# An LSTM step on one Trainium2 core: the next step's gate inputs copied between g and o of each half, and the second half's o product ahead of its i and f products

## The chip, the core and the metric

The kernel runs on one core of a Trainium2 chip. A core has several engines, each with an instruction stream of its own: TensorE (PE) multiplies matrices, VectorE (DVE) and ScalarE (ACT) work element by element, GpSimd (POOL) here gathers rows and adds, SyncE (SP) issues DMA transfers. They wait for each other through semaphores. SBUF is the on-chip memory, PSUM the eight banks into which TensorE writes. The metric is device time in microseconds (us) of the whole program, lower is better.

## The reference, cut to what matters

A graph step and a recurrent step, both on 6250 rows of 256 features. The first adds to each row a weighted sum of its neighbours' projected rows:

```python
x = x + _L0_gnn_ref(_layernorm(x, axis=-1), edge_index, edge_weight, L0_gnn_W_weight, L0_gnn_W_bias)
x = x + _L0_ffn_ref(_layernorm(x, axis=-1)[None], L0_ffn_W_ih, L0_ffn_W_hh, L0_ffn_b_ih, L0_ffn_b_hh, ...)[0]
```

The second is an LSTM with 256 hidden values over the 6250 rows in sequence, and a few cheap terms on its output:

```python
def step(carry, xp):
    h, c = carry
    gates = xp + h @ W_hh.T
    i, f, g, o = jnp.split(gates, 4, axis=-1)
    c = jax.nn.sigmoid(f) * c + jax.nn.sigmoid(i) * jnp.tanh(g)
    h = jax.nn.sigmoid(o) * jnp.tanh(c)
    return ((h, c), h)
...
logits = jnp.einsum('bth,lh->btl', lstm_out, W_lin) + b_lin
g = jax.lax.stop_gradient(jnp.argmax(logits, axis=-1).astype(lstm_out.dtype))[..., None]
w = g * lstm_out
inc = jnp.cumsum(w, axis=1)
prefix = inc - w
suffix = inc[:, -1:, :] - inc
return 2.0 * lstm_out + prefix * fw_att + suffix * bw_att
```

## The kernel before

The 6250 rows are cut into 125 segments of 50 (SEGS, SEGL), and all segments take their LSTM steps together: one step handles 125 columns. A segment's true start state is not known, so 64 steps of warming up (WARM) come first, and then 50 that are kept: 114 steps, numbered by u. Steps 0 to 49 run inside the stage that gathers the graph's rows (`place`). Steps 50 to 113 are the plain steps, with nothing of the graph left beside them: steps 50 to 63 are warm ones, steps 64 to 113 ("far" in the code) also give output. A loop on each engine runs two of them per turn (q = 0 and 1); the branch back stands between an odd and the next even step.

A step's state is two halves x = 0 and 1 of 128 hidden values each, with one chunk k of h for each. TensorE (`recur`, L1679) makes 16 products of 128x128 weights with 128x125 values in float32: for each chunk k of h, each half x and each gate c (0 is g, 1 is i, 2 is f, 3 is o). A product is two matmul passes in the trace, so a step is 32 passes of L1676. The gate inputs (the x part, computed earlier, stored in DRAM and loaded again by SP into `taken_in`) are put into the PSUM banks by ScalarE before the products are added on top: this is called seeding. A step needs a bank for i, f and o of each half (`gates_home`) and half a bank for each half's g (`cell_home`), and two sets of these take turns by the parity of the step.

The order of work is the order in the code; each engine waits only where the code says so. TensorE begins a step with a wait for all of its seeds: `seeded_g`, `seeded[0]`, `seeded[1]`, and for `h_r[0]`. Then come the six products of chunk 0 that go into the first bank and part of the second; then, behind `h_r[1]`, chunk 1 for the first half: i, f (then `if_r[0]`), g (`g_r[0]`). Two more of chunk 0. Then o of the first half, behind `a_if[0]`, and i and f of the second half (`if_r[1]`), g of the second half, in far steps two products of 129 columns that turn an earlier h back by segment (L1707, L1708, `turn_back`), and, behind `a_if[1]`, o of the second half. Such a wait for `a_if` keeps TensorE out of a bank that ScalarE reads.

ScalarE (`step`, L719) does per half: sigmoid of i and f (L698), tanh of g (L701), sigmoid of o (L704), tanh of c (L717). After both halves `seed_loaded` (L682) seeds step u + 2 in one block: g of both halves (L687, 250 columns), then i, f, o of each half (L691, 375 columns each). VectorE (`chain`, L1236) does per half f times c (L1221), i times tanh g (L1223), their sum, the new c (L1229), and o times tanh c, the new h (L1234), then in far steps the output's terms (L1353 to L1358), from which GpSimd sums on. SP (`load_gate_input`, L433) loads the gate inputs of step u once both halves of step u - 2 are seeded.

Of the kernel before, what the change touches and what calls it, by code (L numbers as in the profile page):

```python
# [58 lines left out]
def build(nc, A, out, slow_sweeps=SEGS, tol=TOL):  # L59
# [13 lines left out]
    with ExitStack() as ctx:  # L73
# [226 lines left out]
        o_r = [sem(f"gate_o_ready{x}") for x in range(2)]  # L300
# [288 lines left out]
        def _(act):  # L589
# [91 lines left out]

            def seed_loaded(u, pair, q, w, extra=0):  # L682
                act.wait_ge(xp_l[q], pair * 16 - (SEGL // 2 * 16 - 16))
                for x in range(2):
                    act.wait_ge(a_o[x], u - 1)
                given = taken_in[q].rearrange("p (x c) k -> p x c k", x=2)
                nc.scalar.copy(cell_home(q)[:, 0:2 * SEGS].rearrange("p (x k) -> p x k", x=2),  # L687
                               given[:, :, 0, w:w + SEGS]).then_inc(seeded_g, 1)
                for x in range(2):
                    act.wait_ge(h_r[x], u + extra)  # L690
                    nc.scalar.copy(gates_home(q, x)[:, SEGS:4 * SEGS].rearrange("p (c k) -> p c k", c=3),  # L691
                                   given[:, x, 1:4, w:w + SEGS]).then_inc(seeded[x], 1)

            def gates_apart(u, q, x, far):
                g = gates_home(q, x)
                i_f, o_g = homes(x, q, far)
                act.wait_ge(if_r[x], u - (SEGL - 1))
                nc.scalar.activation(i_f, g[:, SEGS:3 * SEGS].rearrange("p (c k) -> p c k", c=2),  # L698
                                     ACT.Sigmoid).then_inc(a_if[x], 1)
                act.wait_ge(g_r[x], u + 1)  # L700
                nc.scalar.activation(act_g[:, x, :], cell_home(q)[:, x * SEGS:(x + 1) * SEGS], ACT.Tanh  # L701
                                     ).then_inc(a_g[x], 1)
                act.wait_ge(o_r[x], u - (SEGL - 1))
                nc.scalar.activation(o_g, g[:, 3 * SEGS:4 * SEGS], ACT.Sigmoid).then_inc(a_o[x], 1)  # L704
# [14 lines left out]
            def step(u, q, far=False):  # L719
                for x in range(2):  # L720
                    gates_apart(u, q, x, far)
                    tanh_c(u, q, x)
# [49 lines left out]
            seed_loaded(SEGL + 1, SEGL // 2, 1, 1)  # L772
            with act.Fori(SEGL // 2, (WARM - 2) // 2) as it:
                for q in range(2):
                    step(it * 2 + q, q)
                    seed_loaded(it * 2 + (q + 2), it + 1, q, 1)
            for q in range(2):
                step(WARM - 2 + q, q)
                seed_loaded(WARM + q, WARM // 2, q, 2)
            with act.Fori(WARM // 2, STEPS // 2 - 1) as it:  # L780
                for q in range(2):
                    step(it * 2 + q, q, far=True)
                    seed_loaded(it * 2 + (q + 2), it + 1, q, 2)
            for q in range(2):
                step(STEPS - 2 + q, q, far=True)
            act.wait_ge(flg, 1)
            ok = act.value_load(flag[0:1, 0:1], min_val=0, max_val=1)
            with act.If(ok == 0):
# [7 lines left out]
                with act.Fori(0, slow_sweeps) as sweep:  # L796
                    u0, m0 = sweep * SEGL + STEPS, sweep * (SEGL // 2) + STEPS // 2
                    for q in range(2):
                        seed_loaded(u0 + q, m0, q, 2, sweep)
                    act.sem_inc(ago, 1)  # L800
                    with act.Fori(0, SEGL // 2 - 1) as it:
                        u, m = sweep * SEGL + it * 2 + STEPS, sweep * (SEGL // 2) + it + STEPS // 2
                        for q in range(2):
                            step(u + q, q, far=True)
                            seed_loaded(u + (q + 2), m + 1, q, 2, sweep + 1)
                    for q in range(2):
                        step(u0 + (SEGL - 2 + q), q, far=True)
# [668 lines left out]
        def _(pe):  # L1476
# [201 lines left out]
            def recur(u, q, extra=0, back_of=None):  # L1678
# [15 lines left out]
                apart(q, 1, 0, 3).then_inc(o_r[0], 1)  # L1694
                apart(q, 1, 1, 1)
                apart(q, 1, 1, 2).then_inc(if_r[1], 1)
# [4 lines left out]
                pe.wait_ge(a_if[1], u + 1)  # L1701
                apart(q, 1, 1, 3).then_inc(o_r[1], 1)
# [179 lines left out]
```

## Time and profile before

| what | value |
|---|---|
| time, median of 3 runs | 1748.91 us (1748.7 to 1750.14) |
| the profiled execution's own time | 1747.33 us |
| its span, first to last instruction | 1745.4 us |
| TensorE busy | 1452.2 us (83%) |
| VectorE busy | 1361.0 us (78%) |
| GpSimd busy | 1170.4 us (67%) |
| ScalarE busy | 553.8 us (32%) |
| chain that ended last | PE 33%, POOL 26%, DVE 20%, issue 17% |
| matmuls of the plain steps (L1676) | 2048 passes, 257.9 us busy |

The span is first to last instruction of one execution; 1.9 us of its time lie around it. Busy shares are averages over stages with different limits: the plain steps are only the last sixth of the span, from 1428 to about 1710 us, and what a change there is worth has to be read there. The chain that ended last is followed back from the last instruction to whatever released each piece of work; "issue" is time in which an engine waited for nothing that the profile shows. A matmul's end is modelled, about 0.17 us behind the start of the one that follows, so TensorE's start times are the ones to calculate with.

### The profile page before, as it was taken

The numbers are of one execution on the slowest core, as the hardware profiler recorded it, in microseconds if no ns is written. First come the engines' busy times: TensorE is split into PE (matmuls) and PEld (weight loads), VectorE is DVE, ScalarE is ACT, GpSimd is POOL, SyncE is SP. The second block draws the span as 40 slices with busy tenths as digits, with TensorE's granted clock in tenths as the row PEclk, the third lists the DMA queues.
The fourth block names the chain that finished last, engine by engine and source line by source line (L and its number), as shares of the span: only waits on it lengthen the run. The fifth ranks groups of instructions, "written<-read, shape, count | busy, mean of one in ns | idle before, by whom it ended". The sixth has DMA issues, their size and how long they took to land.

```text
span 1745.4 us, 35743 instructions
## 1 busy us (share of the span) xinstructions
PE 1452.2 (83%) x9419; PEld 1234.1 (71%) x9419; DVE 1361.0 (78%) x4075; ACT 553.8 (32%) x1902; POOL 1170.4 (67%) x1235
## 2 busy tenths in 40 slices
PE   6488758787877678898998998988988989999992
PEld 3258646666666536777777777777777778999992
DVE  8999789999999766677777777777777754666666
ACT  1131100000000002333333333333333357777771
POOL 0337867777777477777777777777777720588883
PEclk9799979899999867999999999999999999999996
DMA  8111233334333233444444444444444433333334
GB/s 224 28 48 27 55 97 88 84 88 140 88 90 89 70 100 118 139 141 138 141 140 140 139 130 140 140 140 139 141 139 140 137 132 118 120 119 119 119 107 148
DMA packets 71694, 202.43 MB, mean 116 GB/s; under 512 B 22785, under 2 KB 25046, under 8 KB 70773
## 3 DMA queue, kind: packets, MB, share of 16 engines
q0 software_dynamic: 48048, 116.84, 24.6%
q1 hardware_dynamic: 23600, 85.04, 14.7%
q8 instruction: 20, 0.33, 0.1%
q14 instruction: 26, 0.21, 0.0%
HBM read 160.49 MB, written 41.17 MB: 116 GB/s over the span
## 4 chain that ended last, share of the span: by engine, by line
PE 33%; POOL 26%; DVE 20%; issue 17%; DVEq 1%; ACT 1%; DMA 1%; POOLq 0%; SPq 0%; ACTq 0%
POOL big_a L547 26%; PE bank L1676 13%; PE bank L1601 6%; PE bank L1568 6%; DVE big_a L1027 5%; PE bank L1644 5%; DVE big_a L1023 2%; PE bank L1663 1%; DVE big_c L1025 1%; DVE listed L966 1%; DVE w_ih L966 1%; PE bank L1670 1%; DVE big_b L1082 1%; DVE big_c L1076 1%; DVE stats L939 1%
## 5 line engine op out<-in xcount | busy, mean ns | idle before, releaser
L547 POOL DMA_INDIRECT big_a<-support_scratch,stg_g x636 | 607.6, 955 | 200.2 <-issue 192.2
L1644 PE MATMUL bank<-big_a,big_c 128*125 128x256 f32 x1272 | 407.7, 412 | 81.4 <-issue 49.3
L1082 DVE TENSOR_TENSOR big_b<-big_b,bank 125x256 f32 x881 | 365.9, 415 | 79.4 <-PE bank L1644 63.3
L1076 DVE TENSOR_SCALAR big_c<-consts_sb,listed 128x125 f32<-128x125 f32 x881 | 319.8, 364 | 74.7 <-PE bank L1644 62.0
L1644 PEld LDWEIGHTS bank<-big_a,big_c 128*125 128x125 f32 x1272 | 200.6, 195 | 163.4 <-DVE big_c L1076 101.2
L520 POOL DMA_INDIRECT big_a<-support_scratch,stg_g x245 | 233.5, 953 | 88.1 <-issue 71.3
L1676 PE MATMUL bank<-big_c 128*128 128x125 f32 x2048 | 257.9, 282 | 11.0 <-issue 5.3
L1676 PEld LDWEIGHTS bank<-big_c 128*128 128x128 f32 x2048 | 240.9, 191 | 20.9 <-issue 11.4
L1601 PE MATMUL bank<-big_a,big_c 128*125 128x256 f32 x490 | 151.3, 446 | 89.5 <-DVE big_b L1082 78.0
L1663 PEld LDWEIGHTS bank<-xt,w_ih 128*128 128x128 f32 x1600 | 211.3, 193 | 15.6 <-ACT xt L601 3.5
L1670 PEld LDWEIGHTS bank<-big_c 128*128 128x128 f32 x1600 | 210.3, 192 | 10.7
L1663 PE MATMUL bank<-xt,w_ih 128*128 128x125 f32 x1600 | 212.4, 276 | 2.7 <-ACT xt L601 2.6
L1670 PE MATMUL bank<-big_c 128*128 128x125 f32 x1600 | 210.7, 275 | 0.0
L1568 PEld LDWEIGHTS bank<-big_a,big_c 125*128 125x128 f32 x1600 | 195.1, 201 | 18.0 <-DVE big_a L1027 14.6
L1568 PE MATMUL bank<-big_a,big_c 125*128 125x128 f32 x1600 | 195.2, 283 | 11.5 <-DVE big_a L1027 11.5
L1601 PEld LDWEIGHTS bank<-big_a,big_c 128*125 128x125 f32 x490 | 93.3, 212 | 136.3 <-DVE big_c L1076 92.5
L671 ACT ACTIVATE pr<-bank,gate_bias 128x125 f32<-128x125 f32 x400 | 113.0, 366 | 67.8 <-PE bank L1663 66.9
L627 ACT CAST stg_g<-listed 128x12 uint32 (+4 forms) x84 | 15.8, 190 | 354.3 <-PE bank L1601 279.6
L717 ACT ACTIVATE big_c<-big_c 128x125 f32<-128x125 f32 x228 | 70.3, 308 | 173.1 <-DVE big_c L1229 165.6
L562 POOL TENSOR_TENSOR listed<-listed 125x256 f32<-125x256 f32 x50 | 36.3, 726 | 116.7 <-DVE listed L1358 116.5
L710 ACT ACTIVATE big_c<-bank 128x250 f32<-128x250 f32 x100 | 37.9, 379 | 222.3 <-PE bank L1670 222.3
L500 POOL TENSOR_TENSOR pr<-pr,b_gnn 125x256 f32<-125x256 f32 x50 | 75.0, 1517 | 31.2 <-ACT pr L612 30.5
(244 smaller groups left out, 1866.6 us busy)
## 6 DMA issues: line engine op xcount, KB each, us to landing
big_c<-gate_input_scratch SPq DMA_DIRECT2D x64, 508.0 KB, 3.3
gate_input_scratch<-pr SPq DMA_DIRECT2D x50, 508.0 KB
big_a<-support_scratch,stg_g POOLq DMA_INDIRECT x881, 2.8
support_scratch<-pr SPq DMA_DIRECT2D x12, 448.0 KB
big_b<-in_x SPq DMA_DIRECT2D x2, 1904.0 KB
out<-big_a SPq DMA_DIRECT2D x2, 1456.0 KB
big_b<-in_x SPq DMA_DIRECT2D x1, 1792.0 KB
out<-big_a SPq DMA_DIRECT2D x1, 1344.0 KB
```

The lines of the kernel that those rows point to most:

```text
L520: pool.indirect_dma_start(out=ring[:, s, :], out_offset=None, in_=sup_d, in_offset=bass.IndirectOffsetOnAxis(ap=stg_g[:, q, j:j + 1], axis ...
L547: pool.indirect_dma_start(out=ring[:, s, :], out_offset=None, in_=sup_d, in_offset=bass.IndirectOffsetOnAxis(ap=stg_g[:, q, n:n + 1], axis ...
L671: ins = nc.scalar.activation(gate_in[q][:, 4 * x + c, 2:XW], bank[2 + x][:, c * SEGS:(c + 1) * SEGS], ACT.Identity, bias=bias[:, 4 * x + c ...
L1027: V.tensor_tensor(col_v[:, q], col_h.rearrange("p c (o n) -> p c o n", o=1).broadcast_to([EP, CC, 2, NPOS]), given[:, 0:2, :].rearrange("p ...
L1076: V.tensor_scalar(oneh[:, s % HOTS, 0:SEGS], iota[:, 0:SEGS], src_of[:, ds(t, 1)], w_of[:, ds(t, 1)], ALU.is_equal, ALU.mult).then_inc(oh_ ...
L1082: V.tensor_tensor(at, at, bank[4 + s % PSR][0:SEGS, 0:D], ALU.add).then_inc(added, 1)
L1568: ins = mm(bank[b][:, 0:2 * NPOS], slot_h[:, q, c, :], col_v[:, q, c, :, :].rearrange("p v n -> p (v n)"), start=q == 0 and c == 0, stop=q ...
L1601: mm(bank[4 + s % PSR][0:SEGS, 0:D], oneh[:, s % HOTS, 0:SEGS], ring[:, s % RING, :], start=True, stop=True).then_inc(prod, 1)
L1644: mm(bank[4 + s % PSR][0:SEGS, 0:D], oneh[:, s % HOTS, 0:SEGS], ring[:, s, :], start=True, stop=True).then_inc(prod, 1)
L1663: ins = mm(bank[2 + x][:, c * SEGS:(c + 1) * SEGS], w_ih[:, k, g:g + P], xt[:, q, k, 0:SEGS], start=k == 0, stop=k == 1)
L1670: return mm(bank[b + x][:, c * SEGS:(c + 1) * SEGS], w_hh[:, k, g:g + P], h_s[:, q, k, :], start=False, stop=True, skip_group_check=True)
L1676: return mm(home, w_hh[:, k, g:g + P], h_s[:, q, k, :], start=False, stop=True, skip_group_check=True)
```

## The change

Two things in the plain steps. On TensorE the second half's o product (chunk 1) moves from the end of the step, behind its wait for `a_if[1]`, to directly ahead of the second half's i and f products; that wait and the semaphore `o_r[1]` go. On ScalarE `seed_loaded` behind a step goes; in its place `seed_gates` for the first half and `seed_cells` for g of both halves stand between tanh of g and sigmoid of o of the first half, and `seed_gates` for the second half between these of the second. What they seed is the next step, u + 1, where the block seeded step u + 2; the seed of step 51 ahead of step 50 goes as well. The number of instructions stays but for those waits.

```diff
--- before.py
+++ after.py
@@ -297,7 +297,7 @@
         seeded_g = sem("cell_gates_seeded")
         g_r = [sem(f"gates_ready{x}") for x in range(2)]
         if_r = [sem(f"gates_i_f_ready{x}") for x in range(2)]
-        o_r = [sem(f"gate_o_ready{x}") for x in range(2)]
+        o_r = sem("first_gate_o_ready")
         a_if = [sem(f"act_i_f_done{x}") for x in range(2)]
         a_g = [sem(f"tanh_g_done{x}") for x in range(2)]
         a_o = [sem(f"act_o_done{x}") for x in range(2)]
@@ -679,29 +679,40 @@
                 nc.scalar.copy(bank[b + x][:, 0:4 * SEGS].rearrange("p (c k) -> p c k", c=4),
                                home[q][:, 4 * x:4 * x + 4, w:w + SEGS]).then_inc(seeded[x], 1)
 
+            def seed_gates(u, q, x, w, extra=0):
+                act.wait_ge(a_o[x], u - 1)
+                act.wait_ge(h_r[x], u + extra)
+                nc.scalar.copy(gates_home(q, x)[:, SEGS:4 * SEGS].rearrange("p (c k) -> p c k", c=3),
+                               taken_in[q][:, 4 * x + 1:4 * x + 4, w:w + SEGS]).then_inc(seeded[x], 1)
+
+            def seed_cells(q, w):
+                nc.scalar.copy(cell_home(q)[:, 0:2 * SEGS].rearrange("p (x k) -> p x k", x=2),
+                               taken_in[q].rearrange("p (x c) k -> p x c k", x=2)[:, :, 0, w:w + SEGS]
+                               ).then_inc(seeded_g, 1)
+
+            def taken(pair, q):
+                act.wait_ge(xp_l[q], pair * 16 - (SEGL // 2 * 16 - 16))
+
             def seed_loaded(u, pair, q, w, extra=0):
-                act.wait_ge(xp_l[q], pair * 16 - (SEGL // 2 * 16 - 16))
+                taken(pair, q)
+                seed_cells(q, w)
                 for x in range(2):
-                    act.wait_ge(a_o[x], u - 1)
-                given = taken_in[q].rearrange("p (x c) k -> p x c k", x=2)
-                nc.scalar.copy(cell_home(q)[:, 0:2 * SEGS].rearrange("p (x k) -> p x k", x=2),
-                               given[:, :, 0, w:w + SEGS]).then_inc(seeded_g, 1)
-                for x in range(2):
-                    act.wait_ge(h_r[x], u + extra)
-                    nc.scalar.copy(gates_home(q, x)[:, SEGS:4 * SEGS].rearrange("p (c k) -> p c k", c=3),
-                                   given[:, x, 1:4, w:w + SEGS]).then_inc(seeded[x], 1)
-
-            def gates_apart(u, q, x, far):
-                g = gates_home(q, x)
+                    seed_gates(u, q, x, w, extra)
+
+            def i_f_and_g(u, q, x, far):
                 i_f, o_g = homes(x, q, far)
                 act.wait_ge(if_r[x], u - (SEGL - 1))
-                nc.scalar.activation(i_f, g[:, SEGS:3 * SEGS].rearrange("p (c k) -> p c k", c=2),
+                nc.scalar.activation(i_f, gates_home(q, x)[:, SEGS:3 * SEGS].rearrange("p (c k) -> p c k", c=2),
                                      ACT.Sigmoid).then_inc(a_if[x], 1)
                 act.wait_ge(g_r[x], u + 1)
                 nc.scalar.activation(act_g[:, x, :], cell_home(q)[:, x * SEGS:(x + 1) * SEGS], ACT.Tanh
                                      ).then_inc(a_g[x], 1)
-                act.wait_ge(o_r[x], u - (SEGL - 1))
-                nc.scalar.activation(o_g, g[:, 3 * SEGS:4 * SEGS], ACT.Sigmoid).then_inc(a_o[x], 1)
+
+            def gate_o(u, q, x, far):
+                i_f, o_g = homes(x, q, far)
+                if x == 0:
+                    act.wait_ge(o_r, u - (SEGL - 1))
+                nc.scalar.activation(o_g, gates_home(q, x)[:, 3 * SEGS:4 * SEGS], ACT.Sigmoid).then_inc(a_o[x], 1)
 
             def gates(u, q, x):
                 g = bank[x]
@@ -716,10 +727,19 @@
                 act.wait_ge(c_r[x], u + 1)
                 nc.scalar.activation(act_c[:, x, :], c_s[:, 1 - q, x, :], ACT.Tanh).then_inc(a_c[x], 1)
 
-            def step(u, q, far=False):
-                for x in range(2):
-                    gates_apart(u, q, x, far)
-                    tanh_c(u, q, x)
+            def step(u, q, far, pair=None, w=2, extra=0):
+                i_f_and_g(u, q, 0, far)
+                if pair is not None:
+                    taken(pair, 1 - q)
+                    seed_gates(u + 1, 1 - q, 0, w, extra)
+                    seed_cells(1 - q, w)
+                gate_o(u, q, 0, far)
+                tanh_c(u, q, 0)
+                i_f_and_g(u, q, 1, far)
+                if pair is not None:
+                    seed_gates(u + 1, 1 - q, 1, w, extra)
+                gate_o(u, q, 1, far)
+                tanh_c(u, q, 1)
 
             def take_and_seed(u, q, w):
                 for x in range(2):
@@ -769,20 +789,16 @@
             for x in range(2):
                 gates(SEGL - 1, 1, x)
                 tanh_c(SEGL - 1, 1, x)
-            seed_loaded(SEGL + 1, SEGL // 2, 1, 1)
             with act.Fori(SEGL // 2, (WARM - 2) // 2) as it:
                 for q in range(2):
-                    step(it * 2 + q, q)
-                    seed_loaded(it * 2 + (q + 2), it + 1, q, 1)
-            for q in range(2):
-                step(WARM - 2 + q, q)
-                seed_loaded(WARM + q, WARM // 2, q, 2)
+                    step(it * 2 + q, q, False, it + q, 1)
+            step(WARM - 2, 0, False, WARM // 2 - 1, 1)
+            step(WARM - 1, 1, False, WARM // 2)
             with act.Fori(WARM // 2, STEPS // 2 - 1) as it:
                 for q in range(2):
-                    step(it * 2 + q, q, far=True)
-                    seed_loaded(it * 2 + (q + 2), it + 1, q, 2)
-            for q in range(2):
-                step(STEPS - 2 + q, q, far=True)
+                    step(it * 2 + q, q, True, it + q)
+            step(STEPS - 2, 0, True, STEPS // 2 - 1)
+            step(STEPS - 1, 1, True)
             act.wait_ge(flg, 1)
             ok = act.value_load(flag[0:1, 0:1], min_val=0, max_val=1)
             with act.If(ok == 0):
...
@@ -1691,15 +1705,14 @@
                 for c in (2, 3):
                     apart(q, 0, 1, c)
                 pe.wait_ge(a_if[0], u + 1)
-                apart(q, 1, 0, 3).then_inc(o_r[0], 1)
-                apart(q, 1, 1, 1)
-                apart(q, 1, 1, 2).then_inc(if_r[1], 1)
+                apart(q, 1, 0, 3).then_inc(o_r, 1)
+                for c in (3, 1, 2):
+                    ins = apart(q, 1, 1, c)
+                ins.then_inc(if_r[1], 1)
                 pe.wait_ge(a_g[0], u + 1)
                 apart(q, 1, 1, 0).then_inc(g_r[1], 1)
                 if back_of is not None:
                     turn_back(back_of, q)
-                pe.wait_ge(a_if[1], u + 1)
-                apart(q, 1, 1, 3).then_inc(o_r[1], 1)
 
             def turn_back(n, q):
                 if not isinstance(n, int) or n > 0:
```

ScalarE in the loop of far steps, an even step and its seeding, as it stood before (L698 is sigmoid of i and f, L701 tanh of g, L704 sigmoid of o, L717 tanh of c, L687 and L691 the seeding copies):

```order
L701 ACTIVATE big_c<-bank 128x125 [waits gates_ready0]
L704 ACTIVATE bank<-bank 128x125 [waits gate_o_ready0]
L717 ACTIVATE big_c<-big_c 128x125 [waits c_ready0]
L698 ACTIVATE bank<-bank 128x250 [waits gates_i_f_ready1]
L701 ACTIVATE big_c<-bank 128x125 [waits gates_ready1]
L704 ACTIVATE bank<-bank 128x125 [waits gate_o_ready1]
L717 ACTIVATE big_c<-big_c 128x125 [waits c_ready1]
L683 ISA
L687 COPY bank<-big_c 128x250 [waits act_o_done1,act_o_done0,gate_input_loaded0]
L690 REGISTER_ALU
L691 COPY bank<-big_c 128x375 [waits h_ready0]
L691 COPY bank<-big_c 128x375 [waits h_ready1]
```

The same place now (L705 is sigmoid of i and f, L708 tanh of g, L685 `seed_gates`, L689 `seed_cells`, L715 sigmoid of o, L728 tanh of c):

```order
L708 ACTIVATE big_c<-bank 128x125 [waits gates_ready0]
L694 ISA
L685 COPY bank<-big_c 128x375 [waits h_ready0,act_o_done0,gate_input_loaded1]
L689 COPY bank<-big_c 128x250
L715 ACTIVATE bank<-bank 128x125 [waits first_gate_o_ready]
L728 ACTIVATE big_c<-big_c 128x125 [waits c_ready0]
L705 ACTIVATE bank<-bank 128x250 [waits gates_i_f_ready1]
L708 ACTIVATE big_c<-bank 128x125 [waits gates_ready1]
L685 COPY bank<-big_c 128x375 [waits h_ready1,act_o_done1]
L715 ACTIVATE bank<-bank 128x125
L728 ACTIVATE big_c<-big_c 128x125 [waits c_ready1]
```

The three copies stand in three places inside the step instead of behind it, and read the other parity's input (`gate_input_loaded1`).

TensorE in the same loop, one even step, before (L1676 is `apart`, L1707 and L1708 `turn_back`):

```order
L1681 REGISTER_ALU [waits cell_gates_seeded]
L1676 MATMUL bank<-big_c 128x125 [waits h_ready0,gates_seeded1,gates_seeded0]
L1676 MATMUL bank<-big_c 128x125 x5
L1676 MATMUL bank<-big_c 128x125 [waits h_ready1]
L1676 MATMUL bank<-big_c 128x125 x4
L1676 MATMUL bank<-big_c 128x125 [waits act_i_f_done0]
L1676 MATMUL bank<-big_c 128x125 x2
L1676 MATMUL bank<-big_c 128x125 [waits tanh_g_done0]
L1706 REGISTER_ALU
L1707 MATMUL bank<-big_c 125x129 [waits output_terms_ready]
L1708 MATMUL bank<-big_c 125x129
L1676 MATMUL bank<-big_c 128x125 [waits act_i_f_done1]
```

And now (L1690 is `apart`, L1720 the first of `turn_back`):

```order
L1695 REGISTER_ALU [waits cell_gates_seeded]
L1690 MATMUL bank<-big_c 128x125 [waits h_ready0,gates_seeded1,gates_seeded0]
L1690 MATMUL bank<-big_c 128x125 x5
L1690 MATMUL bank<-big_c 128x125 [waits h_ready1]
L1690 MATMUL bank<-big_c 128x125 x4
L1690 MATMUL bank<-big_c 128x125 [waits act_i_f_done0]
L1690 MATMUL bank<-big_c 128x125 x3
L1690 MATMUL bank<-big_c 128x125 [waits tanh_g_done0]
L1719 REGISTER_ALU
L1720 MATMUL bank<-big_c 125x129 [waits output_terms_ready]
```

The product that waited for `act_i_f_done1` has moved up among the three behind `act_i_f_done0`; the first product of the step waits for both halves' seeds in either kernel.

## Rows read from the trace of the kernel before

**Rows 1.** Busy time by stretch: ten warm steps, then 44 far steps.
```profile
core 0: us, PE busy (x) PEld busy (x) DVE busy (x) ACT busy (x) POOL busy (x), PEclk, DMA share, GB/s
1437.02:1481.27 44.25, 40.36 (x320) 37.68 (x321) 21.11 (x81) 32.10 (x111) 0.00 (x0) 1.00 0.37 117
1507.25:1701.55 194.30, 190.30 (x1584) 184.92 (x1585) 129.56 (x485) 141.30 (x485) 156.22 (x221) 1.00 0.36 115
```
**Rows 2.** Chain that ended last, shares in the window 1604 to 1614 us.
```profile
by line: PE bank L1676 90.1%; PE bank L1707 4.5%; PE bank L1708 4.4%; issue 3.6%
```
**Rows 3.** Instructions in time, an even far step: start us, us, engine, line, passes merged.
```profile
1603.67 0.49 PE L1676 MATMUL bank<-big_c 128*128 128x125 f32 x2
...
1604.34 3.63 PE L1676 MATMUL bank<-big_c 128*128 128x125 f32 x30 [0.18 <-issue]
...
1606.39 0.36 ACT L698 ACTIVATE bank<-bank 128x250 f32<-128x250 f32 x1 [0.53 <-PE bank L1676]
1606.67 0.27 ACT L701 ACTIVATE big_c<-bank 128x125 f32<-128x125 f32 x1
...
1607.31 0.29 DVE L1229 TENSOR_TENSOR big_c<-bank,big_c 128x125 f32<-128x125 f32 x1
1607.33 0.26 ACT L704 ACTIVATE bank<-bank 128x125 f32<-128x125 f32 x1 [0.39 <-PE bank L1676]
...
1607.63 0.31 ACT L717 ACTIVATE big_c<-big_c 128x125 f32<-128x125 f32 x1
...
1607.80 0.39 PE L1707 MATMUL bank<-big_c 128*125 128x129 f32 x2
1607.84 0.36 ACT L698 ACTIVATE bank<-bank 128x250 f32<-128x250 f32 x1
...
1608.03 0.38 PE L1708 MATMUL bank<-big_c 128*125 128x129 f32 x2
1608.14 0.26 ACT L701 ACTIVATE big_c<-bank 128x125 f32<-128x125 f32 x1
...
1608.26 3.96 PE L1676 MATMUL bank<-big_c 128*128 128x125 f32 x32
...
1609.29 0.36 ACT L687 COPY bank<-big_c 128x250 f32<-128x250 f32 x1
1609.42 0.29 DVE L1234 TENSOR_TENSOR big_c<-bank,big_c 128x125 f32<-128x125 f32 x1 [0.37 <-ACT big_c L717]
1609.59 0.87 ACT L691 COPY bank<-big_c 128x375 f32<-128x375 f32 x2
```
**Rows 4.** The same view in warm steps, TensorE's matmuls and one weight load.
```profile
1437.02 3.65 PE L1676 MATMUL bank<-big_c 128*128 128x125 f32 x30 [0.19 <-issue]
1440.96 3.94 PE L1676 MATMUL bank<-big_c 128*128 128x125 f32 x32 [0.30 <-ACT big_c L698]
1445.20 0.49 PE L1676 MATMUL bank<-big_c 128*128 128x125 f32 x2 [0.30 <-ACT big_c L698]
...
1485.21 3.75 PEld L1676 LDWEIGHTS bank<-big_c 128*128 128x128 f32 x32 [0.48 <-ACT big_c L698]
```
**Rows 5.** First products of step 50; last product of step 112 and step 113.
```profile
1428.11 3.69 PE L1676 MATMUL bank<-big_c 128*128 128x125 f32 x30 [1.25 <-DVE big_c L1234]
...
1705.47 3.96 PE L1676 MATMUL bank<-big_c 128*128 128x125 f32 x32
```
**Rows 6.** The same view: ScalarE's g and o back to back, in an earlier step.
```profile
1415.66 0.27 ACT L712 ACTIVATE big_c<-bank 128x125 f32<-128x125 f32 x1
1415.81 0.28 ACT L713 ACTIVATE big_c<-bank 128x125 f32<-128x125 f32 x1
```
**Rows 7.** One line's instructions, min/median/max: ScalarE's 375-column copies, SP's loads.
```profile
L691 ACT COPY bank<-big_c x116: 460/463/469, 1446.5 to 1698.4; 128x375 f32<-128x375 f32 x116
...
DMA to landing us min/median/max: 3.1/3.3/5.9
```
**Rows 8.** Busy time by stretch, columns as rows 1: a stretch with lower clock.
```profile
262.00:306.00 44.00, 35.58 (x217) 30.03 (x218) 43.59 (x76) 2.00 (x11) 33.89 (x33) 0.92 0.35 89
```

More of the change, by code:

```diff
@@ L797, in _ @@
                     u0, m0 = sweep * SEGL + STEPS, sweep * (SEGL // 2) + STEPS // 2
-                    for q in range(2):
-                        seed_loaded(u0 + q, m0, q, 2, sweep)
+                    seed_loaded(u0, m0, 0, 2, sweep)
                     act.sem_inc(ago, 1)
@@ L803, in _ @@
                         for q in range(2):
[L804 to L807, printed above, removed]
+                            step(u + q, q, True, m + q, 2, sweep + 1)
+                    step(u0 + (SEGL - 2), 0, True, m0 + (SEGL // 2 - 1), 2, sweep + 1)
+                    step(u0 + (SEGL - 1), 1, True)
         @block.vector
```

## The prediction

> **What bounds the kernel now.** I read the busy time by stretch first. In the ten warm steps TensorE is busy 40.36 of 44.25 us, in the 44 far steps 190.30 of 194.30; a warm step takes 44.25 / 10 = 4.425 us, a far one 194.30 / 44 = 4.416, at full granted clock (1.00) [rows 1]. ScalarE, the engine with the moved work, is busy 32.10 / 10 = 3.2 us of a step [rows 1]. So TensorE bounds the plain steps nearly alone, and ScalarE has 1.2 us of room in a step. Next the chain of waits in the window of two far steps: products and turn-backs are 99% of it, and the rest "issue", the loop's branch; no ScalarE piece [rows 2]. The reader is to see that nothing waits for the seeding copies now.
>
> Then the instructions in time. I call the start of a step's first product 0. In the even far step that is 1604.34; 30 passes take until 1607.80, 3.46 / 30 = 0.1153 us each, a product (two passes) 0.231 [rows 3]. Sigmoid of i, f of the first half starts at 2.05 (1606.39), 0.20 behind the end of the eighth product; tanh g at 2.33, the new c at 2.97, tanh c at 3.29, i, f of the second half at 3.50, its tanh g at 3.80 [rows 3]. The last product (o of the second half) waits for that second i, f, and starts at 3.92, when the turn-back (1607.80 to 1608.26, 0.46) is just over: the wait costs a far step next to nothing [rows 3]. In warm steps, which have no turn-back, it shows: 0.30 idle by modelled ends before the last product [rows 4]. The block of copies starts at 1609.29, behind the step, and seeds a step two ahead, whose products begin 3.9 us later: 1604.34 + 2 x 4.416 = 1613.17, against 1609.59 + 0.87 = 1610.46 for the end of the copies, 2.7 us in hand [rows 3].
>
> **The change part by part.** (1) The o product moves up. TensorE's work stays at 16 products; the wait for the second half's i, f goes. If nothing else came, a warm step would be 16 x 0.231 = 3.69 us, and 0.44 more where the loop branches (last product at 1603.67, next step's first at 1604.34: 0.67 less one product of 0.23 [rows 3]), 3.91 on average; a far one 3.69 + 0.46 = 4.15, with the branch 4.37. (2) For that the second half's i, f are ready one product later. They are released behind the fifteenth product: 15 x 0.231 + 0.20 = 3.66 in place of 3.50.
>
> (3) First half, ScalarE: i, f at 2.05, tanh g at 2.33 as before, then the two copies ahead of sigmoid o. A start to the next start is less than a duration: 0.30 for the 250-column copy (1609.29 to 1609.59), 0.87 - 0.46 = 0.41 for a 375-column one [rows 3, 7]. What follows a tanh g at once is not to be seen in the plain steps, as o waits there. Bounds: 0.15, a 125-column g and o back to back [rows 6], and 0.27, no overlap at all; I take 0.17, as L717 of 0.31 and L698 of 0.36 are also followed 0.06 to 0.10 before their end [rows 3]. So the first copy starts at 2.50, g's at 2.91, o at 3.21, tanh c at about 3.38 (before 3.29), and ScalarE is free for the second half at 3.59: still ahead of 3.66. The 0.77 us of copies fit, since 0.39 of them fill the wait for o [rows 3] and the rest the room that (2) gives. The first half's h ends by 3.38 + 0.31 + 0.03 + 0.29 = 4.01 (tanh c and the product of VectorE that follows it [rows 3]), in time for the next step. Cost nothing; if the cover fails, each 0.1 there is 0.1 per step.
>
> (4) Second half, and here is the new wait. i, f at 3.66, tanh g at 3.66 + 0.29 = 3.95, the copy that seeds the NEXT step's second half at 3.95 + 0.17 = 4.12; it takes 0.46 [rows 7], end 4.58. The next step's first product waits for all seeds together, the second half's too, though that product does not go into that bank. TensorE restarts 0.05 to 0.06 behind ScalarE's end (1607.84 + 0.36 = 1608.20, product at 1608.26 [rows 3]), so 4.63. And released products begin slower: a pair from a wait lasts 0.49 against 0.39 otherwise (L1707 pair), since the weights are loaded only then: +0.10 [rows 3]. The period is 4.73. TensorE is ready at 3.69 in a warm and 4.15 in a far step (4.13 and 4.59 at the branch), so this wait ends last everywhere, and the saving of (1) and the branch's 0.44 both vanish in it. Behind the wait all sixteen products of the next step are queued, and with them ScalarE and VectorE.
>
> The Trainium skill, "PSUM — Partial Sum Buffer", section "Engine vs sequencer instructions", says that TensorE's queue lets a weight load overlap matmuls in flight. By it the 0.10 could be hidden, period 4.63. The trace has the load itself wait: it starts at 1485.21, with the release by ScalarE, after 0.48 idle [rows 4]; so I keep the 0.10.
>
> The skill's "ScalarE: Activation LUTs", "Rules for kernel authors", budgets about 0.3 us for an instruction and 0.83 ns for an element: by that a 375-column copy would take 0.61 us, and the sum would be 0.15 x 63 = 9 us higher. The trace disagrees, 0.463 [rows 7].
>
> (5) The second half's h starts 1.58 behind its i, f now (1607.84, 1609.42) and takes 0.29 [rows 3], so 3.66 + 1.58 + 0.29 = 5.53; the next step asks for it at its seventh product, 4.73 + 6 x 0.231 = 6.12. Hidden by 0.6. (6) SP is released by seeds. Now a load may start at 4.58 of a step and is read two steps on at 2.50: 2 x 4.73 - 2.08 = 7.4 us, and a landing takes 3.3, at most 5.9 [rows 7]. Hidden. (7) The removed seed of step 51 frees ScalarE before step 50, but step 50 begins behind the first half's h [rows 5] and its i, f 2.05 later. Nothing.
>
> Sum: from the first product of step 50 to that of step 113 are 63 steps. Now: 1705.47 + 0.10 + 0.23 - 1428.11 = 277.69, 4.408 each [rows 5]. Then: 63 x 4.73 = 298.0. Add 0.16 in step 113 for the later i, f of (2). The difference is +20.5 us. The profiled execution took 1747.33, 1.6 below the median of 1748.91; 1767.8 for it, **1769.4 for the median**, 1.2% slower.
>
> Bounds of the unknown. Lower: copy 0.15 behind tanh g, weights hidden: 4.61, +13 us. Upper: no instruction of ScalarE overlaps the next. First half 0.36 + 0.27 + 0.46 + 0.36 + 0.26 + 0.31 = 2.02 behind 2.05, so second i, f at 4.07; then 0.36 + 0.27 + 0.46 to 5.16, period 5.31, +57 us. All rows show overlap, so near the lower.
>
> **The rivals.** A: the new wait isn't reached, TensorE stays the bound, and part (1) gives what it can. It decides at the moment when the second half's copy ends: at or before 3.69 (warm) and 4.15 (far). Price: 14 x (4.425 - 3.91) = 7.2 and 49 x (4.416 - 4.37) = 2.2, so 1739.5, faster by 0.5%. For it: ScalarE has 1.2 us of room [rows 1]. Against it: the place. The copy starts only behind tanh g of the second half, which needs the last product, and 4.58 is 0.4 to 0.9 too late; in the order shown the first product names both seeds. It would take another releaser than the order says. 5%.
>
> B: the first half's copies don't overlap as I assume (every copy at full length, path of the upper bound in the first half only): second i, f at 4.07 in place of 3.66, 0.41 x 63 = 26 more, 1795. Against: L691's pair lasts 0.87, not 0.92, L687 gives way after 0.30 of 0.36 [rows 3]. 5%.
>
> C: the clock. TensorE falls to about 3.7 of 4.73 us busy in warm and 4.15 in far steps, 78 and 88%; in an early stretch with 35.58 of 44 busy (81%) the granted clock was 0.92 on average [rows 8]. If the plain steps got that, the 3.46 us of products on the path become 3.76, +0.30 x 63 = 19, 1788. Against: the warm steps, with a gap of 0.30 in each [rows 4] and 91% busy, have 1.00 [rows 1]. 6%.
>
> D: ScalarE's second copy is cheaper or starts earlier than I read, with a period near TensorE's 4.4: no change, about 1749. 3%.
>
> **How the numbers follow.** Forecast 81%, with its own range 1762 to 1780: period 4.61 to 4.90. Range: 1760 to 1785, which takes in the lower bound and part of B and C; A, D and the ends of B and C are left out, less than 2 in 10. Same means within 0.2%, 3.5 us, about what a measurement tells here from no change. Faster is A, 5%; same is D, 3%; slower is the rest, 92%.
>
> **What would show it.** In the trace after: a row of the waits with TensorE's first product released by the 375-column copy, 63 times (40 to 63 seen), with an idle of 0.3 to 0.9; periods of 4.73 in warm and far steps alike, where now they alternate 4.25 and 4.59; the second half's i, f 3.66 behind the first product; the copy 4.12 to 4.58; no wait of TensorE for the second i, f; ScalarE pieces in the chain in every step; clock 1.00. Wrong if the first product is not released by that copy, if ScalarE starts the second i, f later than 3.7 for want of being free (B), or if passes lengthen (C).

## The result, and the profile after

The changed kernel takes 1766.73 us (median of 6 runs, 1765.17 to 1767.79), the kernel before 1748.81 in the same number of runs: ratio 1.0102, 95% interval 1.0089 to 1.0115, 17.9 us slower. Forecast were 1769.4 and a range from 1760 to 1785. The profiled execution took 1767.55 us, with a span of 1765.8.

Who waited for whom, plain steps of the changed kernel (engine and line, whom it waited for: us in total, times, longest; PEld is TensorE's weight loads):

```profile
PEld bank L1690 <- issue: 42.8, 63, 1.4
...
PE bank L1690 <- ACT bank L685: 31.4, 62, 1.0
...
PE bank L1690 <- DVE big_c L1248: 1.2, 1, 1.2
ACT big_c L728 <- DVE big_c L1243: 0.5, 1, 0.5
```

In this window TensorE waits 62 times for a 375-column seeding copy (step 113, just behind it, makes 63); in the kernel before it never waited for a copy, and [rows 2] had no ScalarE piece. The chain of waits in two far steps has changed hands too:

```profile
by line: PE bank L1690 41.9%; ACT bank L685 22.6%; issue 11.3%; ACT big_c L708 7.6%; ACT bank L705 6.1%; ACT bank L689 5.7%; ACT big_c L728 4.5%; ACT bank L715 3.5%; ACTq L694 1.2%
```

TensorE's products were 90% of it [rows 2], now 42%: the first eight products, then ScalarE up to the second half's copy. A far step in time (start us, duration us, engine, line; L705 sigmoid of i and f, L708 tanh of g, L685 and L689 the copies, L715 sigmoid of o, L728 tanh of c):

```profile
1613.31 3.85 PE L1690 MATMUL bank<-big_c 128*128 128x125 f32 x32 [0.40 <-ACT bank L685]
...
1615.37 0.36 ACT L705 ACTIVATE bank<-bank 128x250 f32<-128x250 f32 x1 [1.54 <-PE bank L1690]
1615.64 0.27 ACT L708 ACTIVATE big_c<-bank 128x125 f32<-128x125 f32 x1
...
1615.79 0.49 ACT L685 COPY bank<-big_c 128x375 f32<-128x375 f32 x1
...
1616.20 0.38 ACT L689 COPY bank<-big_c 128x250 f32<-128x250 f32 x1
...
1616.49 0.26 ACT L715 ACTIVATE bank<-bank 128x125 f32<-128x125 f32 x1
1616.66 0.32 ACT L728 ACTIVATE big_c<-big_c 128x125 f32<-128x125 f32 x1
...
1616.97 0.36 ACT L705 ACTIVATE bank<-bank 128x250 f32<-128x250 f32 x1
...
1617.22 0.38 PE L1721 MATMUL bank<-big_c 128*125 128x129 f32 x2
1617.25 0.27 ACT L708 ACTIVATE big_c<-bank 128x125 f32<-128x125 f32 x1
...
1617.40 0.49 ACT L685 COPY bank<-big_c 128x375 f32<-128x375 f32 x1
...
1617.97 3.69 PEld L1690 LDWEIGHTS bank<-big_c 128*128 128x128 f32 x32 [0.56 <-issue]
1618.00 3.85 PE L1690 MATMUL bank<-big_c 128*128 128x125 f32 x32 [0.39 <-ACT bank L685]
```

Counted from the first product at 1613.31: the second half's sigmoid of i, f starts at 3.66, its copy at 4.09 and ends at 4.58, the next step's first product at 4.69. TensorE itself was ready at 3.91 + 0.22 = 4.13, when its turn-back was over. In the kernel before, two far steps take 8.83, 4.25 and 4.58 in turn: the even one begins at 1604.34 [rows 3], the odd one at 1608.59, 0.33 behind the last product's start, and the next even one here:

```profile
1613.17 0.46 PE L1676 MATMUL bank<-big_c 128*128 128x125 f32 x2 [0.18 <-issue]
```

Now a far step is 4.69, whether the loop branches behind it or not. Warm steps are as long, with a larger gap in them, since they have no turn-back:

```profile
1434.62 3.87 PE L1690 MATMUL bank<-big_c 128*128 128x125 f32 x32 [0.83 <-ACT bank L685]
1439.33 3.87 PE L1690 MATMUL bank<-big_c 128*128 128x125 f32 x32 [0.84 <-ACT bank L685]
```

From step 50's first product to step 113's:

```profile
1429.87 3.92 PE L1690 MATMUL bank<-big_c 128*128 128x125 f32 x32 [1.25 <-DVE big_c L1248]
...
1725.85 3.85 PE L1690 MATMUL bank<-big_c 128*128 128x125 f32 x32 [0.39 <-ACT bank L685]
```

That is 295.98 us, 4.698 per step, against 277.69 [rows 5]: the plain steps lose 18.3 us. They account for the whole of the 17.9. (The two profiled spans differ by 20.4; step 50 begins 1.76 later in this one than in [rows 5], in stages that the change doesn't touch.) The granted clock of the stretch is 1.00 (full speed) in either; columns as in [rows 1], which has the kernel before:

```profile
1437.00:1480.00 43.00, 35.48 (x296) 34.05 (x296) 19.78 (x75) 27.96 (x103) 0.00 (x0) 1.00 0.34 113
1510.00:1720.00 210.00, 192.49 (x1615) 185.36 (x1616) 132.75 (x492) 134.62 (x493) 158.76 (x225) 1.00 0.34 111
```

### The profile page after: what moved, and what is told of

Read it like the earlier page. It is cut to its first block, busy times and chain, and to the rows that moved or that the text cites. A ratio compares the mean times of both kernels' runs of the same rounds, so it can differ in the third digit from the quotient of the medians.

```text
span 1765.8 us, 35807 instructions
## 1 busy us (share of the span) xinstructions
PE 1452.1 (82%) x9419; PEld 1233.4 (70%) x9419; DVE 1361.5 (77%) x4075; ACT 541.7 (31%) x1902; POOL 1170.7 (66%) x1235
## 4 chain that ended last, share of the span: by engine, by line
POOL 28%; PE 24%; DVE 19%; issue 18%; ACT 8%; DVEq 2%; DMA 1%; POOLq 0%; ACTq 0%; SPq 0%
POOL big_a L547 27%; PE bank L1690 7%; PE bank L1615 5%; PE bank L1582 5%; DVE big_a L1041 4%; PE bank L1658 4%; ACT bank L685 3%; DVE big_a L1037 2%; DVE big_c L1039 1%; DVE big_b L1096 1%; ACT big_c L708 1%; DVE listed L980 1%; DVE w_ih L980 1%; DVE big_c L1090 1%; ACT bank L689 1%
## 5 line engine op out<-in xcount | busy, mean ns | idle before, releaser
L1690 PE MATMUL bank<-big_c 128*128 128x125 f32 x2048 | 246.8, 279 | 33.0 <-ACT bank L685 31.8
L1690 PEld LDWEIGHTS bank<-big_c 128*128 128x128 f32 x2048 | 236.7, 191 | 43.4 <-issue 43.4
L1684 PE MATMUL bank<-big_c 128*128 128x125 f32 x1600 | 210.5, 275 | 0.0
L728 ACT ACTIVATE big_c<-big_c 128x125 f32<-128x125 f32 x228 | 70.9, 311 | 170.6 <-DVE big_c L1243 161.4
```

The costliest lines, as they stand in the source:

```text
L1684: return mm(bank[b + x][:, c * SEGS:(c + 1) * SEGS], w_hh[:, k, g:g + P], h_s[:, q, k, :], start=False, stop=True, skip_group_check=True)
L1690: return mm(home, w_hh[:, k, g:g + P], h_s[:, q, k, :], start=False, stop=True, skip_group_check=True)
```

## The experiments

My theory: a step lasts until the second half's seeding copy has ended, because TensorE's first product waits for all seeds. Rivals: the o product's new place is the loss; ScalarE is simply short of time inside a step; the first half's copies are on the path.

### The wait for the second half's seed moved back by five products

```diff
                 pe.wait_ge(seeded_g, u - (SEGL - 1))
-                for x in range(2):
-                    pe.wait_ge(seeded[x], u + 1)
+                pe.wait_ge(seeded[0], u + 1)
...
-                for c in (0, 1):
-                    apart(q, 0, 1, c)
+                apart(q, 0, 1, 0)
+                pe.wait_ge(seeded[1], u + 1)
+                apart(q, 0, 1, 1)
```

> The changed kernel with one line moved: TensorE's wait for the second half's seed stands ahead of the first product that adds into that bank (the sixth of the step) and no longer ahead of the first product. Theory: the first product waits for nothing new, the sixth comes at 4.19 + 1.15 = 5.3, later than the seed at 4.63; period as in the kernel with the o product alone moved: warm 4.19, far 4.17 and 4.59 at the branch, 1744 to 1746, below both kernels. Rival (ScalarE is short of time inside the step, whatever TensorE waits for): no better than 1760. Rival (h of the second half becomes the wait with a longer latency, period 4.5): about 1755.

1741.04 us, ratio to before 0.995 (0.9933 to 0.9967): 25.7 us below the changed kernel, and 8.6 below the kernel before, measured beside it (1749.67). Every copy and every product is where the change put it; only the wait stands later. That settles the cause: ScalarE has the time, and it was the place of one wait that cost it. The gain over before is larger than I expected (1744 to 1746). The trace shows why:

```profile
1445.39 4.04 PE L1690 MATMUL bank<-big_c 128*128 128x125 f32 x32 [0.27 <-DVE big_c L1248]
1449.70 4.04 PE L1690 MATMUL bank<-big_c 128*128 128x125 f32 x32 [0.27 <-DVE big_c L1248]
...
1599.66 3.99 PE L1690 MATMUL bank<-big_c 128*128 128x125 f32 x32
1603.48 0.39 PE L1720 MATMUL bank<-big_c 128*125 128x129 f32 x2
1603.70 0.38 PE L1721 MATMUL bank<-big_c 128*125 128x129 f32 x2
1603.93 3.99 PE L1690 MATMUL bank<-big_c 128*128 128x125 f32 x32
```

A warm step is 4.31 (expected 4.19), a far one 4.27, and it is 4.27 for odd steps too: no step is longer for the loop's branch, which I had put at 4.59.

### The o product's move alone

The kernel before with TensorE's order of the change, seeding in its old block (ScalarE's wait for the second half's o product goes too):

```diff
-                apart(q, 1, 0, 3).then_inc(o_r[0], 1)
-                apart(q, 1, 1, 1)
-                apart(q, 1, 1, 2).then_inc(if_r[1], 1)
+                apart(q, 1, 0, 3).then_inc(o_r, 1)
+                for c in (3, 1, 2):
+                    ins = apart(q, 1, 1, c)
+                ins.then_inc(if_r[1], 1)
...
-                pe.wait_ge(a_if[1], u + 1)
-                apart(q, 1, 1, 3).then_inc(o_r[1], 1)
```

> The kernel before with the other part alone: o product ahead of the second i, f products, seeding still in a block behind the step, two steps ahead. Theory: no seed wait; TensorE's bound returns, but the second half's h, which ends at 3.66 + 1.58 + 0.29 = 5.53, is asked for at the seventh product, so a warm step can't be shorter than 5.57 - 1.38 = 4.19; far steps 4.17 and at the branch 4.59. Sum 14 x 4.20 + 49 x 4.39 = 273.9 against 277.7: about 1745. Rival A of the prediction (TensorE alone decides): 1739.5. Rival (the seeding is not the cause, the product order is): above 1755.

1741.29 us, ratio 0.9957 (0.994 to 0.9973). One of the change's two parts, alone, is worth 8.4 us, and the other takes that and 17.9 more. I had expected 1745. The wait for the second half's h is there, at the seventh product; a second one, which I hadn't expected, stands ahead of a warm step's first product. Far steps of this kernel and then one warm one:

```profile
1599.77 3.99 PE L1677 MATMUL bank<-big_c 128*128 128x125 f32 x32
...
1604.04 4.00 PE L1677 MATMUL bank<-big_c 128*128 128x125 f32 x32
...
1605.14 0.29 DVE L1235 TENSOR_TENSOR big_c<-bank,big_c 128x125 f32<-128x125 f32 x1 [0.37 <-ACT big_c L718]
...
1449.76 4.09 PE L1677 MATMUL bank<-big_c 128*128 128x125 f32 x32 [0.22 <-DVE big_c L1235]
```

The warm step starts behind a wait for the first half's h, and is 4.31 and not 4.20; the far steps are 4.27, even and odd, and not 4.17 and 4.59. In the far step the second half's h ends at 1605.43, 1.39 behind the first product at 1604.04, and the seventh product, which could start at 1.38, starts at 1.45; 32 passes last 4.00, where the changed kernel, which has no such wait, shows 3.85. So 0.12 to 0.15 of the far step's 4.27 is a stall that the modelled ends hide.

### The o product back at the end, seeding as changed

```diff
-                apart(q, 1, 0, 3).then_inc(o_r, 1)
-                for c in (3, 1, 2):
-                    ins = apart(q, 1, 1, c)
-                ins.then_inc(if_r[1], 1)
+                apart(q, 1, 0, 3).then_inc(o_r[0], 1)
+                apart(q, 1, 1, 1)
+                apart(q, 1, 1, 2).then_inc(if_r[1], 1)
...
+                pe.wait_ge(a_if[1], u + 1)
+                apart(q, 1, 1, 3).then_inc(o_r[1], 1)
```

ScalarE's wait for that product comes back with it.

> The changed kernel with one part undone: TensorE's second-half o product stands at the step's end again, behind the wait for that half's sigmoid of i, f; the seeding stays inside the step. Theory (the period is set by the second half's seeding copy, and behind it by TensorE's readiness): second i, f start at about 3.56 instead of 3.66 behind the step's first product, since ScalarE is then the later one; even steps take 4.59 in place of 4.69, but the odd steps, whose last product now stands just ahead of the loop's branch, 4.65 (warm) and 4.82 (far). Sum 14 x 4.62 + 49 x 4.70 = 295 us against 295.5: about 1766, no change from the changed kernel's 1766.7. Rival (the late place of the second i, f product costs its 0.1 to 0.16 in every step): 1757 to 1760. Rival (the o product's move was the loss): back near 1749.

1763.05 us, ratio 1.0076 (1.0059 to 1.0093): 13.4 above before. So the product order was not the loss, but neither was my "no change" right: it is 3.7 below the changed kernel, and from step 50's first product to step 113's it takes 291.8 us against 296.0. The chain of waits shows the first products of an even step, of the odd one behind it and of the next even one (start us, us, what). Behind it stand two rows in time, the odd step's second sigmoid of i, f and its last product:

```profile
1597.90 2.03 PE bank L1689 x16
...
1602.41 0.09 issue
1602.51 2.03 PE bank L1689 x16
...
1606.64 0.38 ACT bank L685
1607.02 0.15 issue
1607.17 2.03 PE bank L1689 x16
```

```profile
1606.06 0.39 ACT L705 ACTIVATE bank<-bank 128x250 f32<-128x250 f32 x1
```

```profile
1606.50 0.48 PE L1689 MATMUL bank<-big_c 128*128 128x125 f32 x2
```

The second sigmoid of i, f starts at 1606.06 - 1602.51 = 3.55, as expected. Even far steps are 4.61, set by the copy, near the 4.59 expected. The odd ones are 4.66: there the next product comes 0.15 behind the copy, and 0.67 behind the start of the last product, as at the branch in [rows 3]. What I had wrong is that odd far step, forecast at 4.82. I had let its last product start at 4.15, but 15 products and the turn-back are 3.46 + 0.46 = 3.92, and it starts at 1606.50 - 1602.51 = 3.99, behind its wait. With the 0.67 to the next step's first product that makes 4.66. So the o product's move, worth 8.4 us with the seeding in its block, costs about 4 with the seeding inside the step: it puts the second i, f 0.1 later, and the seeding copy behind them.

### The second half's copy 500 columns wide

```diff
-                nc.scalar.copy(gates_home(q, x)[:, SEGS:4 * SEGS].rearrange("p (c k) -> p c k", c=3),
-                               taken_in[q][:, 4 * x + 1:4 * x + 4, w:w + SEGS]).then_inc(seeded[x], 1)
+                c0 = 0 if x == 1 else 1
+                nc.scalar.copy(gates_home(q, x)[:, c0 * SEGS:4 * SEGS].rearrange("p (c k) -> p c k", c=4 - c0),
+                               taken_in[q][:, 4 * x + c0:4 * x + 4, w:w + SEGS]).then_inc(seeded[x], 1)
```

> The changed kernel with the second half's seeding copy 500 instead of 375 columns wide (the added quarter is overwritten later, nothing else changes). A 500-column copy took 0.58 in the trace, a 375-column one 0.46. Theory (this copy is on the path in each of the 63 steps): period 4.81, +0.12 x 62 = +7.4, about 1774. Rival (the wait has another cause and the copy is beside the path): 1767.

1772.48 us, ratio 1.0131 (1.0115 to 1.0148), 5.8 above the changed kernel. Two medians that weren't measured side by side are uncertain by about 2 us against each other, so the step is read from the trace: 4.81 from one start to the next, warm.

```profile
1448.19 3.87 PE L1691 MATMUL bank<-big_c 128*128 128x125 f32 x32 [0.94 <-ACT bank L686]
1453.00 3.87 PE L1691 MATMUL bank<-big_c 128*128 128x125 f32 x32 [0.94 <-ACT bank L686]
```

A 500-column copy takes 0.60 at this place, 0.10 more than the 0.49 of 375 columns, and the step grows by the same: 4.70 to 4.81 warm, 4.69 to 4.79 far.

### The first half's copy 500 columns wide

The same edit with `x == 0` in the first line.

> The changed kernel with the FIRST half's seeding copy 500 instead of 375 columns wide (the added quarter is overwritten later). The same +0.12 us of ScalarE per step as in the kernel with the wide second copy, which took 5.8 us more. Theory: this copy has cover, ScalarE would be free for the second i, f at about 3.56 and they are released at 3.66; 0.10 of the 0.12 is hidden: 1767 to 1768. Rival (the chain of waits runs through this copy in every step, so it is on the path): +6 to +7, about 1773.

1768.57 us, ratio 1.0109 (1.0094 to 1.0124), 1.8 above the changed kernel. The far step is 4.71, against 4.69:

```profile
1600.30 3.85 PE L1691 MATMUL bank<-big_c 128*128 128x125 f32 x32 [0.42 <-ACT bank L686]
...
1602.79 0.60 ACT L686 COPY bank<-big_c 128x500 f32<-128x500 f32 x1
...
1603.96 0.38 ACT L706 ACTIVATE bank<-bank 128x250 f32<-128x250 f32 x1
...
1605.01 3.85 PE L1691 MATMUL bank<-big_c 128*128 128x125 f32 x32 [0.41 <-ACT bank L686]
```

The second sigmoid of i, f starts at 3.66 as in the changed kernel; about a fifth of the added 0.10 arrives at the step. So the first half's copies have cover, though the chain leads through them: it follows an engine back to the instruction ahead, and where the engine came free just as it was released, it can't tell the two apart.

### The branch: four steps per turn of TensorE's loop

```diff
-            with pe.Fori(1, SEGL // 2) as it:
-                recur(it * 2 + WARM, 0, 0, it * 2 - 1)
-                recur(it * 2 + (WARM + 1), 1, 0, it * 2)
+            with pe.Fori(0, (SEGL // 2 - 1) // 2) as it:
+                for k in (2, 4):
+                    recur(it * 4 + (WARM + k), 0, 0, it * 4 + (k - 1))
+                    recur(it * 4 + (WARM + 1 + k), 1, 0, it * 4 + k)
```

On the kernel before:

> The kernel before, with TensorE's loop of far steps holding four steps per turn instead of two: 12 branches in place of 24. In the trace of before an even far step takes 4.25 and an odd one, with the branch behind it, 4.58. In the kernel with the o product first, no step shows that difference. Theory: the branch costs 0.33 only where the last product ahead of it has to wait (for the second sigmoid of i, f), since TensorE can't run ahead past that product; 12 branches fewer give 12 x 0.33 = 4.0 us, 1745 to 1746. Rival (odd steps are longer for another reason, their seeds or banks): no change, 1749.

On the kernel with the o product alone moved:

> The kernel with the o product alone moved (block seeding of before), with TensorE's loop of far steps holding four steps per turn instead of two. Theory: the branch is hidden there, behind products that are already queued, so 12 branches fewer give nothing: 1741 to 1742. Rival (a branch costs its 0.33 always, and other savings masked it): 1737.

1743.28 us on the first (ratio 0.9966, 0.9952 to 0.9979), 5.3 below before and more than the 4.0 expected; 1740.87 on the second (0.9954, 0.994 to 0.9967), where the same kernel with two steps per turn had 1741.29. The first trace, one turn:

```profile
1603.79 3.63 PE L1676 MATMUL bank<-big_c 128*128 128x125 f32 x30 [0.18 <-issue]
...
1607.72 3.92 PE L1676 MATMUL bank<-big_c 128*128 128x125 f32 x32
...
1620.37 0.49 PE L1676 MATMUL bank<-big_c 128*128 128x125 f32 x2
1621.09 1.13 PE L1676 MATMUL bank<-big_c 128*128 128x125 f32 x8 [0.23 <-issue]
```

Four steps take 17.30, against 2 x 8.83 = 17.66 with a branch after each pair: 0.36 for a branch, 4.4 us for twelve. The second trace, four steps with one branch among them:

```profile
1601.10 3.99 PE L1677 MATMUL bank<-big_c 128*128 128x125 f32 x32
...
1618.20 3.99 PE L1677 MATMUL bank<-big_c 128*128 128x125 f32 x32
```

They take 17.10, 4.27 each, as with two steps per turn. So a branch shows its cost where the product ahead of it waits for ScalarE, and none where queued work stands ahead of it; of a cost up to 0.12 nothing would be seen there, as the wait for h leaves TensorE that much room. That TensorE's instruction stream can't run ahead past a waiting product is the explanation I hold; the two kernels show when the cost is there, not the mechanism inside.

### The second half's h asked for one product later

The kernel with the o product alone moved, with its order inside the step changed again:

```diff
-                for c in (0, 1):
+                for c in (0, 1, 2):
                     apart(q, 0, 1, c)
                 pe.wait_ge(h_r[1], u + (extra + 1))
...
-                for c in (2, 3):
-                    apart(q, 0, 1, c)
+                apart(q, 0, 1, 3)
+                apart(q, 1, 1, 3)
                 pe.wait_ge(a_if[0], u + 1)
                 apart(q, 1, 0, 3).then_inc(o_r, 1)
-                for c in (3, 1, 2):
+                for c in (1, 2):
```

> The kernel with the o product alone moved (1741.3), and one more of chunk 0's products ahead of the wait for the second half's h, which is so asked for at the eighth product instead of the seventh; the second half's o product goes up by one place too. Theory (in that kernel the second half's h sets the period of 4.27 far and 4.31 warm): that wait goes, since h is then needed 0.23 later, but the first half's sigmoid of i, f starts 0.23 later as well, at 2.28; its h ends at 2.28 + 1.24 + 0.34 + 0.29 = 4.15, and the next step's first product, which needs it, can start at 4.19 at the earliest, with its weights up to 4.29. So the wait moves from the seventh product to the first, and the period stays between 4.19 and 4.29: 1736 to 1741, warm steps as long as far ones. Rival (TensorE's own work is the bound of the far steps at 4.27): far steps stay 4.27 exactly, and the time within 1 us of 1741.

1742.92 us, ratio 0.9962 (0.9949 to 0.9976): 2 us above the range expected, and nothing gained over 1741.29.

```profile
1437.34 3.87 PE L1677 MATMUL bank<-big_c 128*128 128x125 f32 x32 [0.45 <-DVE big_c L1235]
1441.66 3.87 PE L1677 MATMUL bank<-big_c 128*128 128x125 f32 x32 [0.45 <-DVE big_c L1235]
...
1600.80 3.85 PE L1677 MATMUL bank<-big_c 128*128 128x125 f32 x32
...
1605.09 3.85 PE L1677 MATMUL bank<-big_c 128*128 128x125 f32 x32
```

Passes run without a stall inside the step (3.85) and the gap ahead of a warm step's first product has grown, 0.22 to 0.45: the wait for the second half's h is gone, and the one for the first half's has taken its time. Far steps are 4.29, warm 4.32. TensorE's own 4.15 is not reached by any order tried; that the round through both halves' h can't be shorter than about 4.27 is my reading, and no run shows it.

## Why the prediction was right, and where it was not

**The new wait (4)** is what the runs show: its place (the first product, held by the second half's copy), its engine, all 63 steps, a common period for warm and far steps. The kernel with that wait moved is the proof, and the wide second copy shows the slope. Its size was 4.73 and is 4.69 to 4.70. The terms: sigmoid of i, f at 3.66 and 3.66 forecast; copy at 4.09 against 4.12; the copy itself 0.49 long, where [rows 7] had 0.46 in the block. These two misses of 0.03 cancel, so that the end at 4.58 is as forecast by luck. What was mis-sized in the sum is the restart, 0.05 + 0.10 forecast and 0.11 measured. The 0.10 was for the slower start of a released pair of passes. Such a pair is slower here too: the second pass stands 0.18 behind the first, where others are 0.11 apart. But these 0.07 lie inside the step, behind its first pass, and the 3.66, counted from a first pass that begins such a pair too (1613.17 above), has them already; so they were counted twice. Ahead of the first pass are 0.08 from the copy's end to the weight load at 1617.97, and 0.03 to the product. The 63 steps take 295.98 and not 298.0, which is 2.0 of the 2.7 us between 1769.4 and 1766.7; the rest is within the noise of the medians.

The Trainium skill, "PSUM — Partial Sum Buffer", "Engine vs sequencer instructions", has a weight load overlap matmuls in flight. The runs lie between the 4.63 that I worked out for that case and my 4.73. No matmul is in flight at this restart, as TensorE has been ready since 4.13, so these runs have no case of the overlap: the load starts after the wait, and the product 0.03 behind it.

The 0.61 us for a copy, which the prediction works out from the Trainium skill, "ScalarE: Activation LUTs", "Rules for kernel authors", is no fair comparison. The 0.3 us there are for an activation whose bias comes by a pointer, and these copies have none; so the 0.463 measured doesn't speak against it. The sum did not use it.

**The first half (3)** cost nothing, as forecast: ScalarE's tanh of c is at 3.35 (3.38 forecast), and of the 0.10 that the wide first copy added only 0.02 came through, so 0.08 of it was covered. Rival B, the second i, f at 4.07, is out.

**The o product's move (1), and rival A.** This step failed twice, with errors of opposite sign, so that its 1739.5 lies close to the 1741.3 measured for the part alone, by luck. The 0.44 for the branch, which I carried over to the new order, doesn't show there: it belonged to the waiting last product that the move removes, and 0.10 of it was that product's own slower pair. Far steps are 4.27 where I had 4.37. And TensorE's own 3.91 in warm steps (3.69 without the branch) is out of reach, as the waits for both halves' h make them 4.31; I checked h only against the long period of the forecast (5), and never against the short one of the rival. Neither touched the forecast, since the seed wait covers both.

**The clock (rival C)** stayed at 1.00, with TensorE busy 35.48 of 43 us in warm steps; the rival is out. So is rival D, a period near 4.4. **The second half's h (5) and SP's loads (6)**: there is no wait of TensorE or ScalarE for either in the changed kernel, as forecast.

## What to carry to other kernels

When work moves nearer to its use, compare when it ends with the first instruction that waits for it, not with the one that needs its data: here the data was needed five products later, and a wait one line too early turned a gain of 8 us into a loss of 18. After a reorder, redo every wait and every branch at the new period, since a cost that is read in one order (the branch's 0.36) can belong to the wait ahead of it. Count each start from the same kind of pass, or a slow first pair is paid twice. And of a change in two parts, price and run each alone: one was a gain, and the moved seeding, with its wait set right, kept that gain (1741.04) but added none to it (1741.29).

## What the hardware showed that I had not expected

A loop branch on TensorE cost 0.36 us where the last matmul ahead of it waited on a semaphore, and nothing measurable where queued matmuls stood ahead. And the same 375-column copy into PSUM took 0.463 us in a block of copies [rows 7] and 0.494 inside the step, right behind tanh of g:

```profile
L685 ACT COPY bank<-big_c x121: 492/494/496, 1437.1 to 1719.0; 128x375 f32<-128x375 f32 x121
```

The 250-column copy is longer inside the step as well, 0.38 against 0.36 [rows 3]. What makes them longer there no run tells apart.
